# Finishing the last 16 batches in two halves, with all banks and separate buffers

**Profile.** The page is one execution under the profiler, slowest core; times in us unless marked ns, Lnnn a source line. Parts: engine busy times, 40 slices in busy tenths (PEclk is TensorE's granted clock), DMA queues, the critical chain, the costliest instruction groups (busy, mean ns, idle before and its releaser), DMA issues.

```text
span 649.1 us, 15144 instructions
## 1 busy us (share of the span) xinstructions
PE 509.3 (78%) x4853; PEld 353.3 (54%) x4853; DVE 437.5 (67%) x1398; ACT 333.4 (51%) x917; POOL 273.1 (42%) x359
## 2 busy tenths in 40 slices
PE   0205996554756899898999999599998988999996
PEld 0204885443634666466656556365655675665653
DVE  7694999884795788655757866265786755686530
ACT  0303443151334778557557757244774764785552
POOL 4365566646562488603376701327690211121000
PEclk9967998776897979989999999888999999999899
DMA  7999766799886216203127301301640110010000
GB/s 132 150 397 381 228 201 171 229 392 418 291 291 198 68 44 199 81 18 113 57 65 210 124 9 52 115 14 54 188 137 24 46 55 1 26 51 3 17 18 32
DMA packets 56571, 85.99 MB, mean 132 GB/s; under 512 B 25491, under 2 KB 43651, under 8 KB 52904
## 3 DMA queue, kind: packets, MB, share of 16 engines
q0 software_dynamic: 14480, 48.52, 21.5%
q1 hardware_dynamic: 36064, 31.62, 16.3%
q10 hardware_dynamic: 5944, 4.84, 3.6%
HBM read 79.49 MB, written 30.49 MB: 169 GB/s over the span
## 4 chain that ended last, share of the span: by engine, by line
PE 46%; DVE 20%; DMA 12%; issue 11%; ACT 8%; POOL 1%; ACTq 1%; POOLq 0%; DVEq 0%; SPq 0%
PE bank L739 8%; PE bank L700 7%; PE bank L729 6%; PE bank L664 5%; DVE ring L1030 5%; PE bank L715 5%; DMA ring<-x_T 4%; PE bank L650 4%; PE bank L683 3%; ACT ring L1258 3%; PE bank L671 2%; PE bank L656 2%; PE bank L665 2%; DVE ring L892 2%; DVE ring L882 2%
## 5 line engine op out<-in xcount | busy, mean ns | idle before, releaser
L1030 DVE CUSTOM_DVE_ANT_0 ring<-bank,ring 128x176 f32<-128x176 f32 x256 | 120.4, 604 | 108.3 <-PE bank L700 102.1
L1258 ACT ACTIVATE ring<-ring 128x176 f32<-128x176 f32 x256 | 124.3, 490 | 90.2 <-DVE ring L1030 88.4
L534 POOL TENSOR_TENSOR ring<-mask_wide,cols 128x176 f32<-128x176 f32 x128 | 76.3, 601 | 169.1 <-DVE ring L1030 147.0
L739 PE MATMUL bank<-ring,arena 88*32 88x64 f32 x2048 | 93.6, 297 | 4.0 <-ACT ring L1268 2.3
L739 PEld LDWEIGHTS bank<-ring,arena 88*32 88x32 f32 x2048 | 75.9, 242 | 30.8 <-ACT ring L1268 15.5
L700 PE MATMUL bank<-arena,qT_ph 32*64 32x176 f32 x1024 | 70.9, 344 | 16.6 <-issue 7.3
L729 PE MATMUL bank<-ident,ring 128*88 128x128 f32 x512 | 83.4, 287 | 0.0
L1054 DVE TENSOR_SCALAR ring<-ring 128x176 f32<-128x176 f32 x256 | 77.4, 344 | 4.7
L1268 ACT ACTIVATE ring<-bank 88x512 f32<-88x512 f32 x128 | 76.6, 598 | 1.2 <-PE bank L729 1.1
L729 PEld LDWEIGHTS bank<-ident,ring 128*88 128x88 f32 x512 | 51.1, 125 | 31.5 <-DVE ring L1054 15.8
L509 POOL DMA_INDIRECT arena<-in_L_cond_v_blocks,slot_now x44 | 46.1, 1048 | 47.1 <-PE bank L715 38.4
(11 more groups left out here) (198 smaller groups left out, 811.2 us busy)
## 6 DMA issues: line engine op xcount, KB each, us to landing
block_rows<-arena POOLq DMA_DIRECT2D x3, 2048.0 KB, 9.1
arena<-block_rows POOLq DMA_DIRECT2D x3, 2048.0 KB, 12.3
x_T<-ring SPq DMA_DIRECT2D x16, 256.0 KB, 2.2
ring<-x_T SPq DMA_DIRECT2D x16, 256.0 KB, 4.9
q_T<-ring SPq DMA_DIRECT2D x16, 256.0 KB, 4.8
qT_ph<-q_T SPq DMA_DIRECT2D x8, 512.0 KB, 4.4
xT_ph<-x_T SPq DMA_DIRECT2D x8, 512.0 KB
out<-ring SPq DMA_DIRECT2D x32, 128.0 KB, 1.7
```

The lines of the kernel that those rows point to most:

```text
L534: g.tensor_tensor(masks[b % 8], mask_wide[:, bass.ds(at, KEYS)], cols[:, 15:16].broadcast_to([P, KEYS]), op=ALU.add).then_inc(S["mask_read ...
L739: last = mm(bank[4][HD * g:HD * g + HD, (b % 8) * 64:(b % 8) * 64 + 64], vK[0:KC, c, :, b * G + g], pT[b % 2][0:KC, c * 256 + g * 64:c * 2 ...
L1030: v.tensor_tensor_reduce(out=shifted[b % 3][:, j, :], in0=bank[j][:, 0:KEYS], in1=masks[b % 8], scale=-1.0, scalar=3.0e38, op0=ALU.add, op ...
L1258: s_.activation(probs[b % PR][:, j, :], shifted[b % 3][:, j, :], ACT.Exp, scale=-1.0, bias=neg_max[:, 2 * b + j:2 * b + j + 1], accum_out= ...
```

**Timings so far.**

| | us |
|---|---|
| median of 3 runs | 656.48 (655.41 to 656.51) |
| the profiled execution's own time | 650.83 |
| its span in the profile | 649.1 |
| PE busy in the span | 509.3 (78%) |
| DVE busy | 437.5 (67%) |
| ACT busy | 333.4 (51%) |
| POOL busy | 273.1 (42%) |

**Task.**

```python
x = x + einsum('bct,bcd->bdt', x, L0_weights[cond])          # L0
x = x + attention(x, Wq, Wk, Wv, k_blocks, v_blocks, ...)    # L1; its last step: o @ Wo.T   ("y")
H = einsum('btd,od->bto', x, W)                              # L2
xa = einsum('btd,brd->btr', x, A[adapter])                   #     ("lo")
x = x + H + einsum('btr,bor->bto', xa, Bm[adapter]) * s      #     ("x3")
x = x + einsum('bct,bcd->bdt', x, L3_weights[subject]) + b   # L3  ("l3")
```

**Patch.** The pieces of the last unit get functions of their own. `end_y` and `end_lo` work on halves of 8 batches (256 rows). The first `end_y` is issued in the step before the last one of the last phase, ahead of the last batch's product with the values. The four `x3` go to four banks and four buffers, the four `l3` to four banks and four buffers. DVE evicts tiles 1 and 3 of both, ACT tiles 0 and 2. Each engine has its own semaphores for these moves, and TensorE issues `x3` and `l3` in an interleaved order.

```diff
@@ -216,6 +216,8 @@
         masks = [cut(4896 + KEYS * s, KEYS) for s in range(8)]
         x3 = [cut(6304 + 256 * s, 256) for s in range(2)]
         o_t = [cut(6816 + 256 * s, 256) for s in range(2)]
+        end_x3_tiles = [x3[0], x3[1], cut(1056, 256), cut(1408, 256)]
+        end_o = [o_t[0], o_t[1], cut(2464, 256), cut(2816, 256)]
         neg_max = cut(7840, 64)
         p_sum = cut(7904, 64)
         p_inv = cut(7968, 64)
@@ -236,8 +238,20 @@
             merged_k_out merged_v_out slots_out slots_back q_in0 q_in1 x1_unit0 x1_unit1
             orig_in merged_in slots_now k_sorted0 k_sorted1 ktr_done ktr_moved0 ktr_moved1 vtr_done vtr_moved0
             vtr_moved1 mask_ready s_done shifted_done exp_done inv_done norm_done pt_done pt_moved av_done
-            o_moved y_done y_moved lo_done lo_moved x3_done x3_moved l3_done l3_moved out_done0 out_done1""".split()
+            o_moved y_done y_moved lo_done lo_moved x3_done x3_moved l3_done l3_moved out_done0 out_done1
+            end_y_done end_y_moved end_lo_done end_lo_moved end_x3_done end_x3_moved0 end_x3_moved1 end_l3_done end_l3_moved0 end_l3_moved1""".split()
         S = {n: sem(n) for n in names}
+
+        END_Y = (bank[5], bank[0])
+        END_LO = (bank[6], bank[1])
+        END_X3 = (bank[7], bank[2], bank[3], bank[4])
+        END_L3 = (bank[5], bank[0], bank[6], bank[1])
+
+        def end_rows(k):
+            return slice(UROWS + UROWS // 2 * k, UROWS + UROWS // 2 * (k + 1))
+
+        def end_tile(q):
+            return slice(UROWS + P * q, UROWS + P * q + P)
 
         block = ctx.enter_context(nc.Block())
 
@@ -381,8 +395,10 @@
             load_q(0, 0)
             load_q(0, 1)
             phases(sp, phase)
-            for i in range(4, 8):
-                store(PH - 1, i)
+            for q in range(4):
+                sp.wait_ge(S[f"end_l3_moved{q % 2}"], q // 2 + 1)
+                i = 8 * (PH - 1) + 4 + q
+                sp.dma_start(out_rows[i * P:i * P + P, :], end_o[q]).then_inc(S[f"out_done{q % 2}"], 16)
             for s in range(2):
                 sp.wait_ge(S[f"out_done{s}"], 16 * PH * 4)
 
@@ -744,13 +760,60 @@
                         finish((2 * ph - 1, 1, ph), PIECES[step], False)
                     if step - UNIT_AT in PIECES:
                         finish((2 * ph, 0, ph + 1), PIECES[step - UNIT_AT], not later)
+                    if not more and step == STEPS - 2:
+                        end_y(0)
                     if more and 0 <= step - PB < 3:
                         transpose_keys(ph + 1, step - PB, True)
+            def end_y(k):
+                pe.wait_ge(S["o_moved"], (4 * PH - 1 + k))
+                if k == 0:
+                    pe.wait_ge(S["lo_moved"], 2 * PH - 1)
+                else:
+                    pe.wait_ge(S["shifted_done"], 2 * B)
+                for q in range(2):
+                    for h in range(GSZ):
+                        last = mm(END_Y[k][:, 256 * q:256 * q + 256], woT[:, h, q * P:q * P + P], oT_ph[:, h, end_rows(k)],
+                                  start=h == 0, stop=h == GSZ - 1)
+                last.then_inc(S["end_y_done"], 1)
+
+            def end_lo(k):
+                pe.wait_ge(S["end_y_moved"], k + 1)
+                if k == 0:
+                    pe.wait_ge(S["x3_moved"], 4 * (2 * PH - 1))
+                for c in range(2):
+                    last = mm(END_LO[k][:, 0:256], aT[:, c, :], xT_ph[:, c, end_rows(k)], start=c == 0, stop=c == 1)
+                last.then_inc(S["end_lo_done"], 1)
+
+            def end_x3(q):
+                if q == 0:
+                    pe.wait_ge(S["l3_moved"], 4 * (2 * PH - 1))
+                elif q == 1:
+                    pe.wait_ge(S["pt_moved"], B)
+                for c in range(2):
+                    mm(END_X3[q][:, 0:D], xT_ph[:, c, end_tile(q)], wT[:, c, :], start=c == 0, stop=False)
+                pe.wait_ge(S["end_lo_moved"], q // 2 + 1)
+                mm(END_X3[q][:, 0:D], low[:, q * P:q * P + P], bT[:, :], start=False, stop=True).then_inc(S["end_x3_done"], 1)
+
+            def end_l3(q):
+                if q == 0:
+                    pe.wait_ge(S["w3_in"], 16 * BPT * PH)
+                pe.wait_ge(S[f"end_x3_moved{q % 2}"], q // 2 + 1)
+                mm(END_L3[q][:, 0:D], w3_bd[:, 4 + q, :], end_x3_tiles[q], start=True, stop=True).then_inc(S["end_l3_done"], 1)
+
             for u in range(3):
                 transpose_keys(0, u, False)
             phases(pe, phase)
-            for step in sorted(PIECES):
-                finish((2 * PH - 1, 1, PH), PIECES[step], False)
+            end_y(1)
+            end_lo(0)
+            end_x3(0)
+            end_lo(1)
+            end_x3(1)
+            end_l3(0)
+            end_x3(2)
+            end_l3(1)
+            end_x3(3)
+            end_l3(2)
+            end_l3(3)
 
 
         @block.vector
@@ -1076,9 +1139,35 @@
             sort_keys(0, 2, False)
             move_keys(0, 1, False)
             move_keys(0, 2, False)
+            def end_y(k):
+                if k == 0:
+                    dve.wait_ge(S["x1_unit1"], 16 * PH)
+                dve.wait_ge(S["end_y_done"], k + 1)
+                v.tensor_tensor(xT_ph[:, :, end_rows(k)], END_Y[k][:, :].rearrange("p (q r) -> p q r", q=2),
+                                xT_ph[:, :, end_rows(k)], op=ALU.add).then_inc(S["end_y_moved"], 1)
+
+            def end_lo(k):
+                if k == 0:
+                    dve.wait_ge(S["x3_done"], 4 * (2 * PH - 1))
+                dve.wait_ge(S["end_lo_done"], k + 1)
+                v.tensor_tensor(low[:, 256 * k:256 * k + 256].rearrange("p (b t) -> p b t", t=T),
+                                END_LO[k][:, 0:256].rearrange("p (b t) -> p b t", t=T),
+                                adapt[:, B - 16 + 8 * k:B - 8 + 8 * k][:, :, None].broadcast_to([P, 8, T]),
+                                op=ALU.mult).then_inc(S["end_lo_moved"], 1)
+
             phases(dve, phase)
-            for step in sorted(PIECES):
-                finish((2 * PH - 1, 1, B - 16, PH), PIECES[step], False)
+            end_y(0)
+            end_y(1)
+            end_lo(0)
+            end_lo(1)
+            for q in (1, 3):
+                dve.wait_ge(S["end_x3_done"], q + 1)
+                v.tensor_copy(end_x3_tiles[q], END_X3[q][:, 0:D]).then_inc(S["end_x3_moved1"], 1)
+            dve.wait_ge(S["out_done1"], 16 * (4 * PH - 2))
+            for q in (1, 3):
+                dve.wait_ge(S["end_l3_done"], q + 1)
+                v.tensor_scalar(end_o[q], END_L3[q][:, 0:D], b3_all[:, TILES - 4 + q:TILES - 3 + q], None, ALU.add
+                                ).then_inc(S["end_l3_moved1"], 1)
 
 
         @block.scalar
@@ -1277,8 +1366,16 @@
             move_keys(0, 1, False)
             move_keys(0, 2, False)
             phases(act, phase)
-            for step in sorted(PIECES):
-                finish((2 * PH - 1, TILES - 4), PIECES[step], False)
+            act.wait_ge(S["norm_done"], 2 * B)
+            act.wait_ge(S["out_done0"], 16 * (4 * PH - 2))
+            for n, (what, q) in enumerate((("x3", 0), ("x3", 2), ("l3", 0), ("l3", 2))):
+                if what == "x3":
+                    act.wait_ge(S["end_x3_done"], q + 1)
+                    s_.activation(end_x3_tiles[q], END_X3[q][:, 0:D], ACT.Copy).then_inc(S["end_x3_moved0"], 1)
+                else:
+                    act.wait_ge(S["end_l3_done"], q + 1)
+                    s_.activation(end_o[q], END_L3[q][:, 0:D], ACT.Identity, bias=b3_all[:, TILES - 4 + q:TILES - 3 + q]
+                                  ).then_inc(S["end_l3_moved0"], 1)
 
 
 _INS = ["x", "itok_B_1_198", "itok_Bx257_0_4111", "itok_B_37_3939", "itok_B_0_6", "itok_B_0_7", "fside_8xS_0",
```

**Predicted.** The prediction took TensorE's serial end, waiting on evictions, as the bound: 48 passes (10.3 us) plus fill, drain and waits end the last eviction 5.5 us earlier, with 0.3 given back at the stores. Forecast 651.3 us, range 649.8 to 653.0.

**Outcome.** New time over old: 0.9903, so faster.

| | before | after |
|---|---|---|
| median, us | 656.06 (6 runs, 655.26 to 656.65) | 649.38 (6 runs, 649.14 to 650.58) |
| ratio after / before | | 0.9903, 95% interval 0.9890 to 0.9916 |
| the profiled execution's own time | 650.83 | 650.12 |
| its span | 649.1 | 648.4 |
| DVE busy | 437.5 | 437.1 |

The ratio is a cut of 6.4 us (5.5 to 7.2). It is faster, as forecast, but by more than the 5.2 us of the prediction, and the median lies 0.4 us under the range.

The account below looks back on a forecast made before the run.

Parts of the forecast that it names:

- the 5.2 us of the prediction: Whole kernel: 5.5 us less at the end, of which the last stores may give back 0.3 us; forecast time 651.3 us.
- the one forecast: End of the program, last 16 batches: TensorE's chain is strictly serial, busy 13.93 of 18.7 us; the change removes its waits.
- every step of the old end wait for the eviction before it: Old end: each step waits for an eviction, through one x3 bank, one l3 bank and two buffers, within 18.7 us.
- the copy of the last attention output slip by 1.4 us: Ahead of the end: the first half of y, 1.7 us, is queued first, moving the copy from 628.2 to 629.6.
- 5.5 us between the last evictions: End of the last eviction: near 641.4 instead of 646.89, 5.5 us less.
- 0.3 us back to the last stores: After the last evictions: stores start 0.5 to 1 us apart instead of 2.4, which may give back 0.3 us.
- the 11.1 that were summed: Chain from the copy's end at 630.3 to the last eviction's end near 641.4, with 48 TensorE passes of 10.3 us.
- nothing ahead of the change moves: Part of the kernel ahead of 627 us: nothing changes there.
- The sign of the change: Whole kernel: faster by over 0.2% at chance 0.92, within 0.2% at 0.06, slower at 0.02.
- The rival: Tail: TensorE at the lower clock, 56 passes adding 10.6 us, kernel about 662 us; chance of slower 0.02.
- the early half as work taken out of the end: First half of y, 8 passes or 1.7 us: queued ahead of the last batch's product, so taken out of the tail.
- the 0.28 us ahead of the last product: Ahead of the last batch's product with the values: that product had been waiting 0.28 us, which the early half fills.

**Why the prediction was wrong in size: the end as priced, the part ahead of it not constant.**

**The main cause is the one forecast.** At the end of the kernel products waited for evictions, and the change made that end dense. The end is counted here from the start of the last-but-one product of the attention with the values, the last instruction with nothing of the change ahead of it, to the end of the span, and is called the tail. It was 22.74 us and is 17.95, 4.79 less, three quarters of the 6.4 us (5.5 to 7.2) by which the unprofiled runs fell. The two parts were measured alone. With only the four banks, the four buffers and the new order of `x3` and `l3` the tail was 1.73 us shorter, or an estimated 3.37 without a fall of the clock in that execution; with only the halves of `y` and `lo` it was 2.26 shorter.

**What the banks make possible is another order.** The prediction had every step of the old end wait for the eviction before it. That was not so for `x3`: in each of the last four tiles TensorE waited 0.47 us ahead of `l3` (L671), for ACT's eviction of the same tile's `x3`, but the `x3` (L664) of the next tile followed without a wait:

```profile
638.28 0.70 PE L671 MATMUL bank<-ring,w_bd 128*128 128x256 f32 x2 [0.47 <-ACT ring L1204]
...
638.81 1.03 PE L664 MATMUL bank<-wT,xT_ph 128*128 128x256 f32 x4
```

The tiles stood 2.47 us apart (the next such `l3` starts at 640.75) and now stand 1.73 apart, because the next `x3` runs while this one is evicted. No kernel was run with the new order and fewer banks, so it is not shown that it takes four of each.

**The price of the end was right to half a microsecond.** The prediction let the copy of the last attention output slip by 1.4 us; it slipped by 1.57 (3.38 us behind the last-but-one product, 1.81 before). It put 5.5 us between the last evictions, and there were 4.91 (20.53 from the same starting point before, 15.62 after). It gave 0.3 us back to the last stores, which took 0.12 more (2.33 us from the last eviction to the end of the span, 2.21 before). 5.2 us forecast, 4.79 there: the chain from the copy's end to the last eviction's is 11.55 us instead of the 11.1 that were summed. Of that difference 0.25 is a slip in the sum: its own terms, 10.3 of passes, 0.3 to fill and drain, 0.3 of waiting and 0.45 for the last eviction, add up to 11.35.

**The step that failed is "nothing ahead of the change moves".** The prediction put its whole 5.2 us into the end and the rest of the kernel at nothing; the runs fell by 6.4 us, 1.6 more (0.7 to 2.4) than the tail gives. The program ahead is the same, but its duration is not. In eight traces the tail began between 626.36 and 631.72 us, a spread of 5.4 us. The first score came at 210.6 us in the kernel before and between 216.6 and 218.2 in the seven others, two of which are the kernel before with ten unused semaphores and the kernel before with its end repeated. The attention up to the tail then took 415.8 us in the kernel before, at a mean granted clock of 0.96, and 411.1 to 413.5 in the others, at 0.98. The prediction subtracted its sum from the median of 656.48 us, while the profile that it rested on was of an execution of 650.83; these 5.6 us were in the table, and a range of 1.5 us below and 1.7 above had no room for them. The sign of the change was forecast for the right reason; that the time came out below the range and not above it follows from nothing in the prediction.

**Where the missing 1.6 us lie stays open.** In the comparison of the change itself the cut was 6.4 us and the tail gives 4.8. With all evictions put on ACT the cut was 4.9 us (3.4 to 6.4) where its tail gives 5.0, and with the first half of `y` behind the last product 6.7 (1.9 to 11.4) where its tail gives 5.6. With the halves alone the time fell by 4.9 us (2.7 to 7.1) where the tail gives 2.3, and with the banks, buffers and order alone by 4.2 (2.1 to 6.3) where it gives 1.7 to 3.4. Two explanations were tried. Ten unused semaphores alone gave 0.6 us less (from 2.2 less to 1.0 more), which neither supports 1.6 us nor excludes them. And a clock that falls in the old serial end, as it did once at a cost of 1.64 us, did not show in eight repetitions of that end behind dense passes. A third is on record and untested: the kernel before had a median of 656.06 us beside the change and of 654.23 and 655.08 in the two later comparisons, while the kernel after (649.38), the one with the first half of `y` behind the last product (648.95) and the one with all evictions on ACT (649.37), one in each, stood near 649 us. So the six runs of the kernel before may have been long, rather than the change worth more than its tail; the halves alone do not fit this, and the comparisons were not all made on one chip. No trace of an execution of the kernel before of 656 us exists to show where the time lies.

**The rival fell.** The strongest way to a slower kernel was that TensorE would run the new end at the lower clock, for 10.6 us more. The granted clock was 1.00, the 2.4 GHz level, over all 12.24 us from the copy to the last eviction. The one fall that was seen in an end came in a kernel with the old, serial y: it stood behind waits of 0.25 and 0.81 us, the granted clock over y averaged 0.69, between the 1.2 and the 2.4 GHz levels, and y took 5.34 us instead of 3.70.

**Two parts of the change do not pay.** With all evictions on ACT the end took 17.72 us, so sharing them with DVE gains nothing: for each tile ACT needs 0.85 us (0.38 and 0.47) and TensorE 1.73. And issuing the first half of y ahead of the last product costs 0.77 us: issued behind it, the half runs under the copy, and the end takes 17.18 us. The prediction had priced the push of the copy, 1.4 us, and still counted the early half as work taken out of the end; the idle time that it had to fill was not the 0.28 us ahead of the last product but the 0.8 us behind it.

**What to carry to other kernels.**

A serial end of small products is worth counting by TensorE's passes: with banks and buffers enough for the next tile's products to run during this tile's eviction, four of each here, it shrank to about their sum, and who evicted did not matter, since one tile's evictions were shorter than its passes. Work that is free early belongs into the gap where TensorE waits for an eviction, not ahead of the product that this eviction waits for. Before a sum is subtracted from a median, compare that median with the profiled execution's own time: if they differ by more than the gain, measure a change at the end from a common instruction to the end, and widen the range by that difference. Here a base of three runs, 656.48 us, stood 1.40 and 2.25 us above the medians of 17 and of 25 later runs of the same kernel.

**What the runs showed of the hardware.**

The same eight passes of y, behind the same 0.8 us of waiting, took 3.70 us in the kernel before, in the one with ten more semaphores, and nine times in the kernel with the repeated end, and 5.34 us in one execution of the kernel with only the banks, buffers and order changed, where the granted clock averaged 0.69 over them. TensorE's program up to there is that of the kernel before, and in the 3.80 us before that wait TensorE was busy for 3.55, at a granted clock of 1.00.

The Trainium skill, in "TensorE: Matmul & The Clock Gate", section "What's actually happening", says that the monitor behind the clock gate runs free of the kernel, so that the point at which the clock rises after a kernel's start differs from run to run. One fall in twelve passages of y differs from run to run as well; no run here shows that the two have the same cause.

The part ahead of the attention, with the DMA engines busy for 0.78 to 0.83 of the time, took between 210.6 and 218.2 us in traces of almost the same program, and the attention between 411.1 and 415.8, while the tail of the kernel before repeated to 0.01 us in the trace with ten more semaphores.
